# Hybrid transformer block on one core: value products moved between the two ps_t pairs of a quad, and one table of steps

## What was changed

In a quad the order on TensorE was: ps_t pair, ps_s pair 0, step of half 0, ps_s pair 1, ps_t pair, step of half 1, value products. It becomes: ps_t pair, ps_s pair 0, value products, step of half 0, ps_t pair, ps_s pair 1, step of half 1. On ScalarE the copy of ps_o (copy_o) moves from behind the second exp of kb 1 to behind the third exp of kb 0. On the DMA queue's engine move_o goes ahead of load_shift. The tables of the two layers become one, the third and fourth shift stand one quad later, and the down projection is issued in three pieces (part0, part1, down) in three halves. The reciprocals, the scaling of the attention output and the norm statistics of layer B move to the quads that layer A used, or near them.

```diff
@@ -51,16 +51,14 @@
 
 
 FRONT_A = {(2, 0): "norm_A", (2, 1): "qk_even_A", (3, 1): "qk_odd_A", (4, 1): "v_A"}
-FRONT_B_IN_A = {(6, 0): "norm_B", (6, 1): "qk_even_B", (7, 0): "qk_odd_B", (12, 1): "v_B"}
-FRONT_B_IN_B = {(5, 1): "norm_B", (6, 1): "qk_even_B", (7, 1): "qk_odd_B", (8, 0): "v_B"}
-SHIFTS = {(1, 0): "shift0", (5, 0): "shift1", (9, 0): "shift2", (13, 0): "shift3"}
-TAIL_IN_A = {(5, 1): "out_proj", (7, 1): "norm_mid", (8, 0): "gate0", (9, 1): "up0", (10, 1): "gate1",
-             (11, 1): "up1", (13, 1): "gate2", (14, 1): "up2", (15, 1): "down"}
-TAIL_IN_B = {(6, 0): "out_proj", (8, 1): "norm_mid", (9, 1): "gate0", (10, 1): "up0", (11, 1): "gate1",
-             (12, 1): "up1", (13, 1): "gate2", (14, 1): "up2", (15, 1): "down"}
-
-TAIL_IN_LAST = {(6, 0): "out_proj", (8, 1): "norm_mid", (9, 1): "gate0", (11, 0): "up0", (12, 1): "gate1",
-                (14, 0): "up1", (QUADS, 0): "gate2", (QUADS + 1, 0): "up2", (QUADS + 2, 0): "down"}
+FRONT_B = {(6, 0): "norm_B", (6, 1): "qk_even_B", (7, 0): "qk_odd_B", (8, 0): "v_B"}
+SHIFTS = {(1, 0): "shift0", (5, 0): "shift1", (10, 0): "shift2", (14, 0): "shift3"}
+TAIL = {(5, 1): "out_proj", (7, 1): "norm_mid", (8, 1): "gate0", (9, 1): "up0", (10, 1): "gate1",
+        (11, 1): "up1", (12, 1): "gate2", (13, 1): "up2", (14, 1): "part0", (15, 0): "part1", (15, 1): "down"}
+PIECES = {"part0": (0, 1), "part1": (1, 2), "down": (2, TT)}
+
+TAIL_IN_LAST = {(5, 1): "out_proj", (7, 1): "norm_mid", (8, 1): "gate0", (9, 1): "up0", (11, 1): "gate1",
+                (13, 1): "up1", (QUADS, 0): "gate2", (QUADS + 1, 0): "up2", (QUADS + 2, 0): "down"}
 TAIL_ORDER = ["out_proj", "norm_mid", "gate0", "up0", "gate1", "up1", "gate2", "up2", "down"]
 
 
@@ -81,17 +79,18 @@
         self.tail_b = prev - self.tail_layer * NB
         steps = dict(SHIFTS)
         if self.job0 == JOBS - 1:
-            del steps[(13, 0)]
+            del steps[(14, 0)]
         if self.front_a:
             steps.update(FRONT_A)
         if self.job0 == JOBS - 1:
             steps.update(TAIL_IN_LAST)
         elif self.tail:
-            steps.update(TAIL_IN_A if layer == LA else TAIL_IN_B)
+            steps.update(TAIL)
         if self.front_b:
-            steps.update(FRONT_B_IN_A if layer == LA else FRONT_B_IN_B)
+            steps.update(FRONT_B)
         self.steps = steps
-        self.order = {name: i for i, (_, name) in enumerate(sorted(steps.items()))}
+        whole = [name for _, name in sorted(steps.items()) if not name.startswith("part")]
+        self.order = {name: i for i, name in enumerate(whole)}
 
     def number(self, name):
 
@@ -127,7 +126,7 @@
 PROLOGUE = ["norm_A0", "qk_even_A0", "qk_odd_A0", "v_A0",
             "norm_A1", "qk_even_A1", "qk_odd_A1", "v_A1", "shift_first"]
 PROLOGUE_STEPS = len(PROLOGUE)
-RECIP_QUAD = {LA: 2, LB: 3}
+RECIP_QUAD = 2
 HIGH_B_QUAD = 11
 REST_DMAS = 11
 CASTS = 5
@@ -385,11 +384,11 @@
                     group = turn.group_after(g, 3)
                     if group:
                         load_rows(group, first + g + 3)
+                    if turn.job0 or g:
+                        move_o((g - 1) % G, first + g - 1, turn.job - (g == 0))
                     group = turn.group_after(g, 1)
                     if group:
                         load_shift(group[2], turn.number(f"shift{g}"))
-                    if turn.job0 or g:
-                        move_o((g - 1) % G, first + g - 1, turn.job - (g == 0))
                     if g == 0 and turn.tail:
                         spread_recips(turn.job - 1)
                     if g == 1 and turn.front_a:
@@ -465,20 +464,21 @@
                 nc.tensor.matmul(bank, w[:, 128 * hb:128 * hb + 128], normed_t["mid"][:, :],
                                  start=True, stop=True).then_inc(step_written, 1)
 
-            def down_proj(number):
+            def down_proj(number, first=0, last=TT):
                 step_bank(number)
-                for i in range(TT):
+                for i in range(first, last):
                     for hb in range(HB):
                         mm = nc.tensor.matmul(ps_step[:, 128 * i:128 * i + 128],
                                               hidden[:, hb, 128 * i:128 * i + 128], wd[:, 128 * hb:128 * hb + 128],
                                               start=hb == 0, stop=hb == HB - 1)
-                mm.then_inc(step_written, 1)
+                if last == TT:
+                    mm.then_inc(step_written, 1)
 
             def step(turn, u, half):
                 name = turn.steps.get((u, half))
                 if name is None:
                     return
-                number = turn.number(name)
+                number = turn.number("down" if name in PIECES else name)
                 if name == "norm_A":
                     transpose_norm("A", turn.b_a + 1, number)
                 elif name == "norm_B":
@@ -499,8 +499,8 @@
                     project_v("B", number)
                 elif name == "out_proj":
                     out_proj(turn, number)
-                elif name == "down":
-                    down_proj(number)
+                elif name in PIECES:
+                    down_proj(number, *(PIECES[name] if turn.job0 < JOBS - 1 else ()))
                 elif name.startswith("gate"):
                     project_hidden(wg, int(name[-1]), number)
                 elif name.startswith("up"):
@@ -567,18 +567,16 @@
                     scores_t(turn.layer, g, kb, 1, J * quad + 1)
                     if group:
                         scores(group[0], group[2], kb, 0, ahead, turn.job + (g >= 2))
-                    step(turn, u, 0)
-                    if group:
-                        scores(group[0], group[2], kb, 1, ahead, turn.job + (g >= 2))
-                    scores_t(turn.layer, g, kb, 2, J * quad + 2)
-                    scores_t(turn.layer, g, kb, 3, J * quad + 3)
-                    step(turn, u, 1)
                     if turn.job0 or u:
                         before = (u - 1) % QUADS
                         weigh_values(turn.layer if u else turn.tail_layer, before // TT, before % TT,
                                      quad - 1, G * turn.job + g - (kb == 0))
-
-
+                    step(turn, u, 0)
+                    scores_t(turn.layer, g, kb, 2, J * quad + 2)
+                    scores_t(turn.layer, g, kb, 3, J * quad + 3)
+                    if group:
+                        scores(group[0], group[2], kb, 1, ahead, turn.job + (g >= 2))
+                    step(turn, u, 1)
 
             pe.wait_ge(cast, 1)
             transpose_norm("A", 1, 0)
@@ -679,7 +677,7 @@
 
             def step(turn, u, half):
                 name = turn.steps.get((u, half))
-                if name is not None:
+                if name is not None and not name.startswith("part"):
                     number = turn.number(name)
                     if name == "norm_A":
                         copy_norm("A", number)
@@ -706,10 +704,10 @@
                     quad = QUADS * turn.job + u
                     exp(turn.layer, kb, 0, quad)
                     exp(turn.layer, kb, 1, quad)
-                    if kb == 1 and (turn.job0 or g):
-                        copy_o((g - 1) % G, turn.job - (g == 0))
                     step(turn, u, 0)
                     exp(turn.layer, kb, 2, quad)
+                    if kb == 0 and (turn.job0 or g):
+                        copy_o((g - 1) % G, turn.job - (g == 0))
                     exp(turn.layer, kb, 3, quad)
                     if u == 4 and turn.front_a:
                         mid_part("A", turn.b_a, turn.number("qk_odd_A"))
@@ -856,7 +854,7 @@
                         if kb == 0:
                             dve.wait_ge(shift_loaded, 16 * (G * turn.job + g + 1))
                         maxima(group[0], group[2], kb, 0, pairs)
-                    if turn.tail and turn.layer == LA and u == 6:
+                    if turn.tail and u == 6:
                         norm_stats_2("mid", turn.job)
                     step(turn, u, 0)
                     if u == 0 and turn.front_a:
@@ -865,12 +863,10 @@
                         norm_stats_1("B", turn.b_b)
                     elif turn.front_b and u == 3:
                         norm_stats_2("B", turn.b_b + 1)
-                    if u == RECIP_QUAD[turn.layer] and turn.tail:
+                    if u == RECIP_QUAD and turn.tail:
                         reciprocals(turn.job - 1)
                     if group:
                         maxima(group[0], group[2], kb, 1, pairs + 1)
-                    if turn.tail and turn.layer == LB and u == 6:
-                        norm_stats_2("mid", turn.job)
                     step(turn, u, 1)
 
             dve.wait_ge(x_first, 16)
@@ -1007,7 +1003,6 @@
 
             def body(turn):
                 first = G * turn.job
-                late = turn.layer == LB
                 if turn.front_a:
                     norm_1("A", turn.b_a, turn.b_a + 1)
                     norm_2("A", turn.b_a + 1)
```

(6 more changed lines are left out.)

## What the kernel has to compute

```python
x = x + attn_a(layernorm(x), w1, b1, w2, b2)        # 16 heads of 16, softmax(q k^T) v, no mask
x = x + ffn(layernorm(x), w_gate, w_up, w_down)     # silu(gate) * up, hidden 384, weights int32 / 127
x = x + attn_b(layernorm(x), wq, wk, wv, wo)        # rope, scale 1/4, causal mask
x = x + ffn(layernorm(x), w_gate, w_up, w_down)
# x is (8, 512, 128) float32
```

## Baseline

| | before |
|---|---|
| median of 3 runs | 982.75 us |
| the profiled execution's own time | 982.84 us |
| its span | 981.1 us |
| TensorE busy (matmul) | 916.4 us, 93% |
| VectorE busy | 670.9 us, 68% |
| ScalarE busy | 600.3 us, 61% |
| GpSimd busy | 281.6 us, 29% |
| mean granted clock of TensorE | 0.975 of full speed |

### Its profile

One profiled execution on the slowest core, in us unless ns is written; L12 is line 12 of the kernel. 1 busy time (PEld: TensorE's weight loads), 2 busy tenths in 40 slices (PEclk: granted clock), 3 DMA queues, 4 the chain that ended last, 5 costly groups with the idle time before them and its releaser, 6 DMA issues.

```text
span 981.1 us, 19733 instructions
## 1 busy us (share of the span) xinstructions
PE 916.4 (93%) x6208; PEld 413.3 (42%) x6208; DVE 670.9 (68%) x1025; ACT 600.3 (61%) x1290; POOL 281.6 (29%) x371
## 2 busy tenths in 40 slices
PE   2699999999999999999999999999999999999885
PEld 1223333333334343333333555555555555555443
DVE  7588877977778778777776556666665666666413
ACT  1147866776777767767667555666565656565640
POOL 3421230453624434424244152522020202020200
PEclk9569999999999999999999999999999999999998
DMA  3612121122312222131221312232121212121000
GB/s 102 171 28 71 50 68 35 41 67 59 78 42 60 59 64 72 33 79 26 68 46 31 74 45 61 52 81 55 47 55 44 56 45 55 42 58 43 25 23 21
DMA packets 44626, 54.80 MB, mean 56 GB/s; under 512 B 14368, under 2 KB 33312, under 8 KB 44576
## 3 DMA queue, kind: packets, MB, share of 16 engines
q1 hardware_dynamic: 44576, 54.16, 22.0%
HBM read 33.42 MB, written 15.20 MB: 50 GB/s over the span
## 4 chain that ended last, share of the span: by engine, by line
PE 67%; issue 9%; DMA 7%; DVE 6%; ACT 4%; POOL 3%; SPq 3%; ACTq 0%; POOLq 0%; DVEq 0%
PE ps_o L553 17%; PE ps_t L537 15%; PE ps_s L524 12%; PE ps_step L465 8%; PE ps_step L472 4%; DMA recip_cols<-recip 3%; PE ps_step L437 3%; DVE shift_words L823 3%; ACT probs L677 2%; PE ps_s L527 2%; DMA recip<-recips 2%; PE ps_t L540 2%; PE ps_step L432 2%; PE ps_step L443 1%; POOL attn_t L1006 1%
## 5 line engine op out<-in xcount | busy, mean ns | idle before, releaser
L677 ACT ACTIVATE probs<-ps_t 128x512 f32<-128x512 f32 (+3 forms) x1024 | 475.2, 515 | 286.4 <-PE ps_t L540 149.2
L823 DVE TENSOR_REDUCE shift_words<-ps_s 128x2 f32<-128x1024 f32 (+3 forms) x512 | 504.7, 1019 | 173.1 <-PE ps_s L527 92.4
L537 PE MATMUL ps_t<-qr,kr 99*128 99x512 bf16 (+3 forms) x1024 | 290.7, 345 | 5.0 <-ACT probs L677 2.3
L524 PE MATMUL ps_s<-kr,qr 96*128 96x512 bf16 (+3 forms) x1024 | 265.3, 348 | 11.2 <-DVE shift_words L823 6.3
L553 PE MATMUL ps_o<-probs,vaug 128*32 128x512 f32 (+3 forms) x2048 | 232.1, 526 | 0.5
L537 PEld LDWEIGHTS ps_t<-qr,kr 99*128 99x128 bf16 x1024 | 89.4, 97 | 258.5 <-ACT probs L677 113.7
L524 PEld LDWEIGHTS ps_s<-kr,qr 96*128 96x128 bf16 x1024 | 97.7, 98 | 105.1 <-DVE shift_words L823 23.0
L540 PE MATMUL ps_t<-masks_b,identb 128*128 128x128 bf16 x512 | 103.2, 220 | 0.0
L527 PE MATMUL ps_s<-masks_b,identb 128*128 128x128 bf16 x512 | 98.9, 219 | 0.0
L553 PEld LDWEIGHTS ps_o<-probs,vaug 128*32 128x32 f32 x2048 | 40.3, 108 | 109.0 <-ACT probs L677 56.0
L995 POOL TENSOR_TENSOR shift_words<-shift_words 128x16 f32<-128x16 f32 x64 | 13.8, 216 | 242.2 <-DVE shift_words L823 242.2
(11 more groups left out here) (108 smaller groups left out, 701.3 us busy)
## 6 DMA issues: line engine op xcount, KB each, us to landing
parts_a<-qk_parts_A SPq DMA_DIRECT2D x16, 384.0 KB, 4.4
parts_b<-qk_parts_B SPq DMA_DIRECT2D x16, 384.0 KB, 4.4
o_cols<-o_raw SPq DMA_DIRECT2D x256, 16.0 KB
recip_cols<-recip SPq DMA_DIRECT2D x16, 256.0 KB, 3.5
qr<-parts_a SPq DMA_DIRECT2D x32, 96.0 KB
kr<-parts_a SPq DMA_DIRECT2D x32, 96.0 KB
qr<-parts_b SPq DMA_DIRECT2D x32, 96.0 KB
kr<-parts_b SPq DMA_DIRECT2D x32, 96.0 KB
```

Of the source, the lines that this page charges most:

```text
L524: mm = nc.tensor.matmul(bank[:, n, 0:keys], qr[0:SH, g, j, 128 * qt:128 * qt + 128], kr[0:SH, g, j, 0:keys], start=True, stop=layer == LA)
L537: mm = nc.tensor.matmul(bank[:, q0:T], kr[0:KROWS, g, j, 128 * kb:128 * kb + 128], qr[0:KROWS, g, j, q0:T], start=True, stop=layer == LA)
L677: nc.scalar.activation(probs[:, kb % 2, j, q0:T], ps_t[j % 2][:, q0:T], ACT.Exp, scale=1.0 if layer == LA else float(DH) ** -0.5).then_inc ...
L823: nc.vector.tensor_reduce(max_part(g % 2, 0)[:, first:first + TT + 1:TT], ps_s[pair][:, :, 0:keys], AX.X, ALU.max, negate=True).then_inc(m ...
```

## Expected

The prediction took TensorE as the bound (916.4 of 981.1 us busy), so its waits count. Terms: 18 + 7 - 9 - 7 = 9 us slower, 991 us, 8 times in 10 between 970 and 1006.

## Measured

The edit cost 3.8% of the run time.

The changed kernel takes 1020.34 us (median of 4 runs, 1018.67 to 1022.95) beside 982.43 us before; the ratio is 1.0384, with a 95% interval of 1.036 to 1.0408. It is 38 us slower.

What follows compares the result with a forecast made beforehand.

Steps and rivals of the forecast that it cites:

- the price of the earlier normed_mid: Layer B, out_proj to norm_mid: path of 7.4 us, new places about 5 us apart, 1 to 1.5 us more per job, 7 us.
- how many quads copy_o hits: copy_o (0.58 us) ahead of the fourth exp: a kb 0 quad loses about 0.95 us in layer A, 0.45 net in B.
- The exp wait behind only one ps_s pair: Quads without a second step: one ps_s pair (about 0.45 us) covers the exp wait, about 0.36 us lost each; some 18 us in all.
- The gains: Two savings on TensorE: 9 us from the wait for the shift's copy, 7 us from steps no longer right before value products.
- the wait on the shift's copy: TensorE's wait for the shift's copy, 0.34 us with its surroundings, three times a job, mostly goes: 9 us gained.
- steps no longer right before value products: Steps on TensorE no longer stand right before value products: about 0.05 us each, 7 us gained.
- The way to the other side: Evenly spread exps run earlier, exposed waits stay short, VectorE's waits go, gains stand alone: 970 us; faster by over 0.3% had 0.31.

## Looking back

### Why the prediction was wrong in size, and what made the kernel slower

Measured: 982.43 us before, 1020.34 after. The forecast was slower by 9 us, 991 us in a range from 970 to 1006: 18 us for waits on exps and 7 for an earlier normed_mid, less gains of 9 and 7. The side was right, the size was not.

**The main cause.** Two places in the change explain most of the 38 us. In layer B the new table puts the transposition of normed_mid into quad 7, about one quad sooner after the output projection; with it one quad later in layer B (and with it the steps behind it, the down projection again in one piece) the kernel took 1004.54 us, 15.8 us less. And copy_o stands between the third and fourth exp of kb 0; with it behind the fourth exp the kernel took 1007.93 us, 12.4 us less. Against the kernel before as measured beside each of these runs the differences are 14.6 and 11.8 us. The two were not undone together, so that they add up to some 28 us is not shown.

**The step that failed first: the price of the earlier normed_mid.** The forecast said that the path from the output projection to this transposition had taken 7.4 us with a wait at its end, that the new places are about 5 us apart, and that this costs 1 to 1.5 us a job, 7 us in all. The mechanism was right. The term measured 15.8 us, for two reasons. TensorE's idle time was 2.15 us in each of jobs 10 to 14 (0.28 before): the path again took 7.4 us, and 7.4 less 5, the forecast's own figures, would have given 2.4. And during four of these five waits, or within 1.2 us of their end, the granted clock fell to 0.50, 17.07 us in all in jobs 10 to 14; one stretch of 3.41 us made quad 8 take 5.13 us instead of 3.58. The clock was in none of the terms. With normed_mid later, both were gone together: no wait for it in those jobs, clock 1.00 throughout.

**The second: how many quads copy_o hits.** The forecast priced the copy per quad about right: 0.45 us net at kb 0 in layer B, where the trace shows quads 0 and 1 of jobs 10 to 14 longer by 0.49 us. But its sum holds next to nothing for it: five quads in each of jobs 6 and 7 and six in each of jobs 10 to 14 at 0.36 us, with 4 us for job 0, make the 18 us already. And the copy falls into kb 0 of nearly every group, and quad 0 has no second step in any job: in jobs 2 to 5, which were not counted, quad 1 takes 3.89 us instead of 3.12, and 3.40 with the copy behind the fourth exp. Counted in the traces, that copy's later place makes 27 quads about 0.49 us shorter (quad 1 in jobs 1 to 15, quad 5 in jobs 6 to 15, quads 9 and 13 in job 0), 13 us. Not all of it stays: in jobs 10 to 14 quad 3 gets 0.5 us longer in return, because the first product of quad 4 waits for its shift rows anyway. The profiled executions differ by 10.4 us, the medians by 12.4.

**The exp wait behind only one ps_s pair: right in job 0, uneven elsewhere.** The forecast of 0.36 us for a quad without a second step compares with 0.35 to 0.53 us in job 0 (a quad took 2.88 us before and 3.23 to 3.41 after). In jobs 10 to 14, at the same price, quad 2 got 0.34 us longer, but quads 0 and 4 0.1 us shorter. Where the wait comes from went further than the forecast. A quad has two gaps between ps_t pairs, and the two exps of a pair must fit into each. Before, one gap held two ps_s pairs and the other the value products; after, one holds a ps_s pair with the value products, the other a ps_s pair alone. Putting the value products back to the quad's end where no second step stands, but leaving the second ps_s pair behind the second ps_t pair, gave only 3.6 us (1016.74): the short gap was now inside the quad, and such a quad still took 3.32 us (job 0, kb 2 and 3). So it is the split of the work between the two gaps that costs, not which of them is short.

**The gains: right in layer A, small elsewhere.** The forecast gave 9 us for the wait on the shift's copy and 7 for steps no longer right before value products. In jobs 2 to 5, quads 5, 9 and 13 are shorter by 0.40, 0.54 and 0.43 us, and quads that only had a step moved by 0.05 us. With the new order and all tables as before, jobs 1 to 7 of layer A lose 10.8 us; with the new tables they lose only 3.5. In layer B the wait was only about 0.25 us a time beforehand, and quads 9 and 13 gained 0.23 each.

**A wait that no term had: the shift rows.** The forecast gave the new order on the DMA queue, move_o ahead of load_shift, no price. Quad 3 of jobs 10 to 14 takes 2.66 us in the mean instead of 1.61, 5.3 us in all, and at its end the first product of quad 4 waits up to 0.82 us for the rows that load_shift brings; before the change no such wait stood there. With load_shift first again, quad 3 took 2.1 us in jobs 11 to 14, and jobs 13 and 14, at the same clock as in the changed kernel, took 0.8 and 0.6 us less. But the later move_o made job 10 take 58.5 us instead of 53.0 (TensorE and VectorE waited there for the softmax sums, and 10.24 us were at 0.50), and the kernel took 1019.06 us, so that the queue's order cannot just be turned back.

**The way to the other side did not come.** It said that evenly spread exps would make the exposed waits short and 970 us possible. The waits of ps_t weight loads for an exp went from 113.7 to 204.1 us.

**What stays open.** With only TensorE's order, copy_o and the queue's order undone the kernel took 1002.03 us; with the new order and only the tables as before, 1012.01. The parts alone (31 us for the order, 21 for the tables) do not add to the 38. That waits which end at the same time hide one another would explain it, and quad 3's waits in jobs 10 to 14 behave so, but it was not shown for the rest. In the run with the order undone the earlier reciprocals also made TensorE wait up to 3.56 us a job for VectorE, which itself waited for the softmax sums. What is left when normed_mid and copy_o are taken off, about 10 us if they add, was not undone piece by piece; the wait for shift rows is one part of it.

### What to carry to other kernels

When one table of steps replaces two, check each producer-to-consumer path against the shortest stage it now crosses: places that were 8.9 us apart in layer A came, but for the wait, 5.3 us apart in layer B (7.4 us less 2.15), whose later quads are smaller. With two buffers per pair of tiles, split the independent work evenly over the gaps between the pairs, and put a copy that nobody awaits at once behind, not ahead of, the activation that frees a buffer. Price a moved instruction by the number of places that it stands in, and check that the price is in the sum. Add what follows a long idle of TensorE.

### What the runs showed of the hardware that was not expected

In four of five jobs of the changed kernel the granted clock fell to 0.50 during a wait of TensorE of about 2.15 us for normed_mid, or within 1.2 us of its end, but not in the first of them, which waited 2.16 us. With TensorE's order undone the waits were 2.04 us, and one of five was followed by a fall (1.4 us behind its end); with copy_o behind the fourth exp four of five were, with load_shift first five of five (at most 1.6 us behind). In one job of the run with copy_o moved the fall came 0.14 us after the end of a wait of only 0.86 us, and the 2.14 us wait later in that job had none. So the same wait costs either itself alone or itself and about 1.55 us more for a stretch of 3.41 us at 0.50; in job 12 of the changed kernel 6.83 us were at 0.50, and that job took 1.4 us more than job 13. The Trainium skill's page "TensorE: Matmul & The Clock Gate", section "What's actually happening", says that the clock has just two levels, 1.2 and 2.4 GHz; every stretch here agrees (0.50 or 1.00).
